# Expert stages whose tiles stay in PSUM, with a pair of experts interleaved on the partitions

**Profile.** The page is one execution under the profiler, slowest core; times in us unless marked ns, Lnnn a source line. Parts: engine busy times, 40 slices in busy tenths (PEclk is TensorE's granted clock), DMA queues, the critical chain, the costliest instruction groups (busy, mean ns, idle before and its releaser), DMA issues. The chain is left out here.

```text
span 2385.8 us, 50677 instructions
## 1 busy us (share of the span) xinstructions
PE 1873.4 (79%) x16799; PEld 1167.7 (49%) x16806; DVE 1893.2 (79%) x3977; ACT 1354.8 (57%) x3451; POOL 546.9 (23%) x490
## 2 busy tenths in 40 slices
PE   6999787576688887585899999995777686774987
PEld 5999633454333333364333333334455354443775
DVE  4444579788799998587899999997777877886776
ACT  5666467334354544553777777775455554653555
POOL 1000143000355553101455555550000000000000
PEclk7555689788699999797999999997988887885785
DMA  2000095100365662000999999980000000000000
GB/s 73 4 4 4 11 191 118 37 1 0 82 143 132 140 135 50 15 1 11 205 202 202 201 202 202 204 181 15 14 0 13 13 0 13 13 0 28 2 1 19
DMA packets 53549, 172.00 MB, mean 72 GB/s; under 512 B 9136, under 2 KB 34352, under 8 KB 36784
## 3 DMA queue, kind: packets, MB, share of 16 engines
q1 hardware_dynamic: 52272, 168.40, 31.8%
q10 hardware_dynamic: 1152, 1.90, 0.3%
HBM read 165.75 MB, written 2.95 MB: 71 GB/s over the span
## 5 line engine op out<-in xcount | busy, mean ns | idle before, releaser
L810 ACT ACTIVATE m_hwhi<-m_hw 128x512 f16<-128x512 f32 x523 | 326.9, 625 | 209.9 <-DVE m_hw L855 209.8
L836 DVE TENSOR_TENSOR m_hwlo<-m_hw,m_hwhi 128x512 f16<-128x512 f32 x362 | 395.9, 1094 | 0.2
L816 ACT ACTIVATE m_h<-ps 128x512 f32<-128x512 f32 x520 | 308.9, 594 | 74.3 <-PE ps L774 62.7
L747 POOL TENSOR_TENSOR m_hwlo<-m_hw,m_hwhi 128x512 f16<-128x512 f32 x167 | 231.7, 1388 | 456.4 <-ACT m_hwhi L810 407.0
L855 DVE TENSOR_TENSOR m_hw<-m_h,m_comb 128x512 f32<-128x512 f32 x388 | 316.1, 833 | 20.0 <-DMA m_comb<-m_shares 11.3
L780 PE MATMUL ps<-m_hwhi,m_whi 128*128 128x512 f16 x532 | 204.8, 385 | 87.7 <-DVE m_hwlo L836 87.2
L774 PE MATMUL ps<-x_hi,m_whi 128*128 128x512 f16 x652 | 248.9, 382 | 5.2 <-ACTq L805 5.2
L774 PE MATMUL ps<-x_lo,m_whi 128*128 128x512 f16 x652 | 248.8, 382 | 0.0
L774 PE MATMUL ps<-x_hi,m_wlo 128*128 128x512 f16 x652 | 248.6, 381 | 0.0
L780 PE MATMUL ps<-m_hwlo,m_whi 128*128 128x512 f16 x532 | 203.0, 382 | 0.0
L780 PE MATMUL ps<-m_hwhi,m_wlo 128*128 128x512 f16 x532 | 202.8, 381 | 0.0
(11 more groups left out here) (423 smaller groups left out, 4655.9 us busy)
## 6 DMA issues: line engine op xcount, KB each, us to landing
m_comb<-m_shares SPq DMA_DIRECT2D x256, 512.0 KB, 6.4
m_stage<-in_m_w SPq DMA_DIRECT2D x97, 128.0 KB, 6.0
m_stage<-in_m_w SPq DMA_DIRECT2D x33, 192.0 KB, 6.1
lj_w<-in_lj_w SPq DMA_DIRECT2D x6, 768.0 KB, 4.3
lq_w<-in_lq_w SPq DMA_DIRECT2D x1, 1536.0 KB, 5.9
la_w<-in_la_w SPq DMA_DIRECT2D x1, 1280.0 KB, 5.4
rn_rows<-in_L_attn_rows SPq DMA_DIRECT2D x4, 256.0 KB, 4.0
rn_xs<-rn_xn_hi SPq DMA_DIRECT2D x32, 32.0 KB, 2.0
```

Source lines behind the costliest of these rows:

```text
L747: nc.gpsimd.tensor_tensor(hw_lo[:, slot, :], hw[:, n, :], hw_hi[:, slot, :], ALU.subtract)\
L810: nc.scalar.activation(hw_hi[:, k % HB, :], hw[:, n, :], ACT.Copy).then_inc(hi_done, 1)
L816: nc.scalar.activation(h[:, k % 2, :], gate_bank(k), func).then_inc(act_done, 1)
L836: nc.vector.tensor_tensor(hw_lo[:, slot, :], hw[:, n, :], hw_hi[:, slot, :], ALU.subtract)\
```

**Timings so far.**

| what | value |
|---|---|
| median of three runs | 2384.19 us |
| profiled execution, its own time | 2387.65 us |
| its span in the trace | 2385.8 us |
| TensorE matmul busy | 1873.4 us (79%) |
| VectorE busy | 1893.2 us (79%) |
| ScalarE busy | 1354.8 us (57%) |
| GpSimd busy | 546.9 us (23%) |
| moved by DMA | 172.00 MB |

**Task.**

```python
# _L0_ffn_ref: 8 experts of width 256, top 2
h = jax.nn.gelu(jnp.einsum('td,edf->etf', tokens, w1), approximate=False)
out_all = jnp.einsum('etf,efd->etd', h, w2)                    # weighted by softmax of the top 2
# _L1_ffn_ref: 64 experts of width 64, top 6, and a shared one of width 128; gated
h = jax.nn.silu(jnp.einsum('th,eih->eti', x, eg_w)) * jnp.einsum('th,eih->eti', x, eu_w)
routed = jnp.einsum('eti,ehi,te->th', h, ed_w, comb)
# _L2_ffn_ref: 160 experts of width 64, top 8, and a shared one of width 64; not gated
h1 = jax.nn.silu(jnp.einsum('th,eih->eti', x, w_gate))
routed = jnp.einsum('eti,ehi->th', h1 * combine.T[:, :, None], w_down)
```

**Patch.** Tiles between the hidden product and the low part are no longer written to SBUF: ScalarE and VectorE write their results over the bank they read. Ungated stages use four such banks in turn (NB = 4), gated ones three, with one bank for the product that goes through the function, whose result goes to `h`. Only the tiles whose low part GpSimd makes are weighted into an SBUF tile (`hw_pool`). The low part on VectorE runs one tile behind the weighting instead of two. The two experts of a unit alternate on the partitions (the weights are laid out so), and one DMA of 64 times two rows brings the shares where two of 64 times one row did. The first body is written out by itself, so the tiles of zeros that it was fed, and the down products on them, go. GpSimd makes one of four low parts where not gated, two of four where gated, as before.

```diff
-    bodies = U // UB
-    assert bodies * UB == U
-    AHEAD = 2 if gated else 4
-    LAG = 4
+    LAG = NQ
     HB = 2 * UB
+    NB = 3 if gated else 4
     ON_POOL = (1, 3) if gated else (1,)
     ON_DVE = tuple(n for n in range(NQ) if n not in ON_POOL)
     ps = S.psum
     acc = [ps[:, n, :] for n in range(NQ)]
...
-    h, hu, hw = sb("h", [P, 2, QW], F32), sb("hu", [P, 2, QW], F32), sb("hw", [P, 4, QW], F32)
+    h = sb("h", [P, 2, QW], F32) if gated else None
+    hw_pool = sb("hwp", [P, NQ, QW], F32)
+    hw_hi, hw_lo = sb("hwhi", [P, HB, QW], F16), sb("hwlo", [P, HB, QW], F16)
     warm = sb("warm", [P, 1], F32)
-    hw_hi, hw_lo = sb("hwhi", [P, HB, QW], F16), sb("hwlo", [P, HB, QW], F16)
...
-    def gate_bank(k):
-        return ps[:, 4 + (2 * (k % 2) if gated else k % 4), :]
-
-    def up_bank(k):
-        return ps[:, 5 + 2 * (k % 2), :]
-
-    def wait_low(engine, u, n):
-
-        if n in ON_POOL:
-            engine.wait_ge(lo_pool, u * len(ON_POOL) + (ON_POOL.index(n) + 1))
-        else:
-            engine.wait_ge(lo_dve, u * len(ON_DVE) + (ON_DVE.index(n) + 1))
+    def bank(k):
+        return ps[:, 8 - NB + k % NB, :]
+
+    def acted(k):
+        return h[:, k % 2, :] if gated else bank(k)
+
+    def weighted(k):
+        return hw_pool[:, k % NQ, :] if k % NQ in ON_POOL else bank(k)
+
+    def fixed(unit, per, more):
+        return unit * per + more
+
+    def each_body(engine, body):
+
+        body(fixed, lambda each: each, True)
+        with engine.Fori(0, U // UB - 1) as j:
+            body(lambda unit, per, more: j * (UB * per) + ((UB + unit) * per + more),
+                 lambda each: j * each + 2 * each, False)
+
+    def wait_low(engine, at, k):
+
+        s, n = k // NQ, k % NQ
+        lo, own = (lo_pool, ON_POOL) if n in ON_POOL else (lo_dve, ON_DVE)
+        engine.wait_ge(lo, at(s, len(own), own.index(n) + 1))
...
+            def spread(row, s):
+                many = 2 if halves else 1
+                sp.dma_start(comb[:, s, :], route.rows[bass.ds(row, many)].unsqueeze(0)
+                             .broadcast_to([P // many, many, N])).then_inc(comb_got[s], 16)
+
             for s in range(UB):
-                sp.wait_ge(split_done, s + 1)
                 sp.dma_start(stage[:, s, :], weights[s]).then_inc(slot_got[s], 16)
             sp.wait_ge(route.stored, 16 * len(route.turns))
             for s in range(1 if halves else 0, UB):
-                for half in range(2):
-                    row = 2 * (s - 1) + half if halves else s // 2
-                    sp.dma_start(comb[half * 64:half * 64 + 64, s, :], route.rows[row:row + 1].broadcast_to([64, N]))\
-                        .then_inc(comb_got[s], 16)
-            with sp.Fori(0, bodies - 1) as j:
+                spread(2 * (s - 1) if halves else s // 2, s)
+            with sp.Fori(0, U // UB - 1) as j:
                 for s in range(UB):
-                    sp.wait_ge(split_done, j * UB + (UB + s + 1))
+                    sp.wait_ge(split_done, j * UB + (s + 1))
                     sp.dma_start(stage[:, s, :], weights[bass.ds(j * UB + (UB + s), 1)]
                                  .rearrange("u p c -> p (u c)")).then_inc(slot_got[s], 16)
-                    sp.wait_ge(hw_done, j * (4 * UB) + (4 * UB + 4 * s + 4))
-                    for half in range(2):
-                        row = j * (2 * UB) + (2 * (UB + s - 1) + half) if halves else j * (UB // 2) + (UB + s) // 2
-                        sp.dma_start(comb[half * 64:half * 64 + 64, s, :],
-                                     route.rows[bass.ds(row, 1)].broadcast_to([64, N])).then_inc(comb_got[s], 16)
+                    sp.wait_ge(hw_done, j * (NQ * UB) + (NQ * s + NQ))
+                    spread(j * (2 * UB) + 2 * (UB + s - 1) if halves else j * (UB // 2) + (UB + s) // 2, s)
...
-            nc.gpsimd.memset(w_hi[:, UB - 1, :], 0.0)
-            nc.gpsimd.memset(w_lo[:, UB - 1, :], 0.0)
-            nc.gpsimd.memset(hw[:], 0.0)
-            nc.gpsimd.memset(hw_hi[:], 0.0)
-            nc.gpsimd.memset(hw_lo[:], 0.0).then_inc(zeroed, 1)
-            pool.wait_ge(zeroed, 1)
-            pool.sem_inc(split_done, UB)
             if halves:
-                nc.gpsimd.memset(comb[:, 0, :], 1.0).then_inc(comb_got[0], 32)
...
-            with pool.Fori(0, bodies) as j:
+            def body(at, turn, first):
                 for s in range(UB):
-                    u = j * UB + s
-                    pool.wait_ge(down_done, j * (4 * UB) + 4 * s + LAG)
-                    pool.wait_ge(slot_got[s], j * 16 + 16)
+                    if not first:
+                        pool.wait_ge(down_done, at(s - UB, NQ, NQ))
+                    pool.wait_ge(slot_got[s], turn(16))
                     pool.sem_inc(split_start, 1)
                     nc.gpsimd.tensor_copy(w_hi[:, s, :], stage[:, s, :]).then_inc(split_hi, 1)
-                    pool.wait_ge(split_hi, u + 1)
+                    pool.wait_ge(split_hi, at(s, 1, 1))
                     nc.gpsimd.tensor_tensor(w_lo[:, s, :], stage[:, s, :], w_hi[:, s, :], ALU.subtract)\
                         .then_inc(split_done, 1)
                     for n in ON_POOL:
-                        low(u, n, (4 * s - 4 + n) % HB)
+                        if not first or s > 0:
+                            low(at, NQ * (s - 1) + n)
+
+            each_body(pool, body)
             for n in ON_POOL:
-                low(U, n, (4 * U - 4 + n) % HB)
+                low(fixed, NQ * (U - 1) + n)
...
-            def down(s, n, slot):
+            def down(k):
                 for a, b in ((w_hi, hw_hi), (w_hi, hw_lo), (w_lo, hw_hi)):
...
-            with pe.Fori(0, bodies) as j:
-                for s in range(UB):
-                    pe.wait_ge(split_done, j * UB + (s + 1 + UB))
-                    for n in range(NQ):
-                        k = 4 * s + n
-                        kk = j * (4 * UB) + k
-                        pe.wait_ge(act_done, kk + (5 - AHEAD))
-                        product(gate_bank(k), slice(0, P), s, n).then_inc(gate_done, 1)
-                        if gated:
-                            pe.wait_ge(hu_done, kk + 1)
-                            product(up_bank(k), slice(P, 2 * P), s, n).then_inc(up_done, 1)
-                        wait_low(pe, j * UB + s, n)
-                        down((s - 1) % UB, n, (k - LAG) % HB)
-            for n in range(NQ):
-                wait_low(pe, U, n)
-                down(UB - 1, n, (4 * U - 4 + n) % HB)
+                    last = nc.tensor.matmul(acc[k % NQ], a[:, k // NQ % UB, COLS - P:COLS], b[:, k % HB, :], start=False,
+                                            stop=False, skip_group_check=True)
+                last.then_inc(down_done, 1)
+
+            def body(at, turn, first):
+                for k in range(NQ * UB):
+                    s, n = k // NQ, k % NQ
+                    if n == 0:
+                        pe.wait_ge(split_done, at(s, 1, 1))
+                    if gated:
+                        if not first or k > 0:
+                            pe.wait_ge(act_done, at(s, NQ, n))
+                        product(ps[:, 4, :], slice(0, P), s, n).then_inc(gate_done, 1)
+                    if not first or k >= NB:
+                        gone = k - NB
+                        if gone % NQ in ON_POOL:
+                            pe.wait_ge(hw_done, at(gone // NQ, NQ, gone % NQ + 1))
+                        else:
+                            wait_low(pe, at, gone)
+                    if gated:
+                        product(bank(k), slice(P, 2 * P), s, n).then_inc(up_done, 1)
+                    else:
+                        product(bank(k), slice(0, P), s, n).then_inc(gate_done, 1)
+                    if not first or k >= LAG:
+                        wait_low(pe, at, k - LAG)
+                        down(k - LAG)
+
+            each_body(pe, body)
+            for k in range(NQ * (U - 1), NQ * U):
+                wait_low(pe, fixed, k)
+                down(k)
...
-            nc.scalar.activation(warm[:], hw[:, 0, 0:1], func)
-
-            def high(k, n):
-                nc.scalar.activation(hw_hi[:, k % HB, :], hw[:, n, :], ACT.Copy).then_inc(hi_done, 1)
-
-            with act.Fori(0, bodies) as j:
-                for k in range(4 * UB):
-                    kk = j * (4 * UB) + k
-                    act.wait_ge(gate_done, kk + 1)
-                    nc.scalar.activation(h[:, k % 2, :], gate_bank(k), func).then_inc(act_done, 1)
-                    act.wait_ge(hw_done, kk + 4 * UB)
-                    high(k - 1, (k - 1) % 4)
+            def high(k):
+                nc.scalar.activation(hw_hi[:, k % HB, :], weighted(k), ACT.Copy).then_inc(hi_done, 1)
+
+            def body(at, turn, first):
+                for k in range(NQ * UB):
+                    s, n = k // NQ, k % NQ
+                    act.wait_ge(gate_done, at(s, NQ, n + 1))
```

(161 more changed lines are left out.)

**Outcome.**

| | before | after |
|---|---|---|
| median, four runs each | 2385.94 us | 2267.09 us |
| lowest to highest | 2383.55 to 2390.29 | 2263.75 to 2269.29 |
| span of the profiled execution | 2385.8 us | 2264.8 us |
| VectorE busy | 1893.2 us | 1687.6 us |
| GpSimd busy | 546.9 us | 388.3 us |

A forecast was written before the change was run, and what follows sets the result against it. VectorE was taken to set the pace in the expert stages. Gains of 43 us (gated), 39 (ungated) and 5 (zero work) sum to 87 us, so 2297 us; the prediction given was 2293 us, range 2266 to 2330.

The forecast's parts named there:

- What bounds the kernel before: Expert stages: VectorE sets the pace, 5.8 us a unit in `m2`, 4.8 its own work, the rest a clash with GpSimd.
- The gated stage, 43 us forecast: 33 gated units fall from 9.1 to 7.75 us, TensorE becoming the limit: 33 x 1.3 = 43 us gained.
- The ungated stages, 39 us forecast: 97 ungated units gain 0.4 us each rather than 0.6, held by the DMA engines: about 39 us.
- second wall: Ungated stages: DMA engines, 93% busy at 202 GB/s, give 217 GB/s when full, so a unit needs 5.4 us.
- this way out: Ungated stages: reading two rows in turn loads the DMA engines less, so the matmul bound gives 2275 us; no separate chance.
- The first unit's zero work, 5 us forecast: First unit's products on zeroed tiles go, 12 matmuls in each of three stages: some 5 us gained.
- The way to slower: Paired-row transfer a fifth slower: 97 units lose 1.0 us each, about 2435 us; slower by over 0.2% given 0.05.

**Why the time fell, and by more than forecast.**

The main cause: before, VectorE set the pace in the three expert stages, and between a fifth and a quarter of its time there went to waiting for GpSimd where both had SBUF operands (for a unit, 128 hidden columns, it was busy 5.8 us against 4.5 after the change in the ungated stages, 8.8 against 6.6 in the gated one). The change took that wait away, and TensorE's matmuls, full to 100.00 of 100 us, now set the pace. With every tile put back in SBUF and all else of the change kept, the kernel took 2340.3 us against 2267.1; with GpSimd's work then cut to one column an instruction it took 2265.3. The change also takes the clash away in a second manner, by the order of VectorE's work, and in the gated stage that alone was enough for most of the gain.

The forecast was 2293 us with a range of 2266 to 2330, and 2267.1 lies 1 us inside it. It summed 87 us of gain where 119 came. One term was too small, and the width of the range only just covered it; that is luck.

**What bounds the kernel before: right.** It was read as VectorE at 5.8 us a unit, 4.8 of them its own work and the rest a clash with GpSimd, inferred from one instruction that reads PSUM and keeps its 676 ns while others of its size averaged 1.09 us. Afterwards the low parts average 680 ns and VectorE needs 87 of 100 us. Its own work was put a little too high: an instruction of 0.70 us that starts at 1304.33 is followed by the next at 1304.94, so they overlap, and a unit keeps VectorE busy for 4.5 us, not 4.8 (6.6 in the gated stage, not 6.8). That changed nothing, since TensorE's 5.15 and 7.75 us lie above both.

The Trainium skill states this rule in SBUF — State Buffer, section "Who interferes with whom": a VectorE instruction with two SBUF inputs contends with a GpSimd instruction that reads SBUF, one with at most one SBUF input, outside the 2-port modes, does not, and the loser blocks fully. The runs agree: 1.65 us beside GpSimd with both operands in SBUF, 0.68 with one in PSUM. The one of 1.65 us began while GpSimd's was under way and ended 0.56 us after it, so it did most of its own 0.68 us of work only then.

**The gated stage, 43 us forecast: the size was right, the reason incomplete.** It gained 45.7 us and its unit fell to 7.75 us, as computed. But the forecast put all of it down to operands in PSUM and passed over a line of the diff: VectorE's low part moved from two tiles behind the weighting to one. That line alone, in the kernel before, took the stage from 308.1 to 275.3 us and the whole kernel to 2351.8 us (2388.3 for the kernel before in the same series), since GpSimd's low part then runs beside the product that already read PSUM. With that order in place, PSUM operands are worth the last 11 us of the stage (273.6 to 262.4 with all else equal). PSUM operands with the old order were not run, so they may well have brought the whole gain by themselves: the two remedies overlap, and the order is shown to be enough for most of it, not to be needed.

**The ungated stages, 39 us forecast: too low, and this is the step that failed.** The forecast took the DMA engines as a second wall: 93% busy at 202 GB/s, so 217 GB/s when full, so 5.4 us a unit and 0.4 us gained by each of 97 units. A unit took 5.15 us and gained about 0.66: 64 us instead of 39, which is most of what the sum missed. With their starts and ends the two stages gained 71.1 us. The 217 GB/s were no ceiling of the engines but went with two transfers that span 64 partitions each. One transfer over 128 partitions runs at 224 GB/s with the engines 0.62 busy, from which about 360 GB/s when full may be estimated; no run filled the engines that way. The forecast named this way out, with 2275 us for it, and held it less likely. The page of the profile before could have told: the weights of one later stage come to all 128 partitions in a single transfer of 1,536 KB that lands in 5.9 us, which is 267 GB/s with its start-up time in it, more than the supposed ceiling.

```profile
lq_w<-in_lq_w SPq DMA_DIRECT2D x1, 1536.0 KB, 5.9
```

The arithmetic of the wall itself was sound. With the two 64-partition transfers put back alone, the kernel took 2294.0 us, its DMA engines full at 215 GB/s and a unit in 5.44 us. No run parts the span of a transfer from the number of transfers. But from 1200 to 1300 us the traces have 5,179 packets for 20.15 MB before and 5,665 for 22.82 MB after, about as many for each MB, while the engines' share fell from 0.92 to 0.63: each packet took longer, an estimated 0.29 us against 0.18, and there were not more of them.

The Trainium skill's SBUF — State Buffer, section "Door 1: The DMA port swizzle", says that the partitions which a transfer reaches set how many of the 16 ports it can use, and that adding 64 to the partition switches to the other of a cluster's two ports; it gives 436 GB/s for all ports and about 218 for partitions 0 to 63. The measured 215 to 217 GB/s for two transfers over 64 partitions each agree with the second figure; no run here reaches the first.

**The transfer by itself is worth nothing before and 27 us after.** Put alone into the kernel before, it cut the engines' busy share from 0.93 to 0.56 and left the time alone (2384.9 us beside 2387.7 for the kernel before in the same series, ratio of the runs 0.9991, interval 0.9974 to 1.0008), since VectorE set the pace. It pays only once the wait for GpSimd is gone.

**The first unit's zero work, 5 us forecast,** was not measured by itself. By the forecast's own figures it is 12 matmuls in three stages at 0.215 us, which makes 7.7 us and not 5. The steady units account for some 109 of the 117 us that the three stages gained, so about 7 are left for all starts and ends. How much of that is the zero work stays open.

**The way to slower,** a paired-row transfer a fifth slower, went the other way: it loads the engines by 40% less (0.93 to 0.56).

**What to carry to other kernels.**

Where VectorE and GpSimd work side by side, look for VectorE instructions of one size with two durations; give the long ones an operand in PSUM, or order them so that GpSimd's piece falls beside one that reads PSUM already. The reordering is one line and was worth 37 us here, alone in the kernel before (2351.8 against 2388.3 us). Before a DMA busy share is taken for a wall, see how many partitions each transfer spans and whether some other transfer of the same kernel runs faster; and judge such a fix in the kernel where the earlier limit is gone.

**What the runs showed of the hardware that was not expected.**

- The clash holds both engines. GpSimd's cast of 128x256 took 860 ns beside VectorE's SBUF work and 397 ns beside its PSUM work; with its instructions cut to one column in a kernel with all tiles in SBUF, its weight subtraction still averaged 621 ns in `m2`. One of them, of 0.64 us, started 0.10 us after a VectorE weighting and ended 0.05 us after it; another in `m1`, started beside the product that reads PSUM, took 0.19 us.
- Writing a VectorE product over the PSUM bank that it reads costs little: 699 ns, against 691 ns into SBUF.
- The busy share of the DMA engines can read over 1: 1.04 at 215 GB/s. At 0.93 and 202 GB/s they already were near it, yet a transfer of another shape brought the same bytes at 0.56.
- The granted clock of the first 300 us, in which nothing was changed, was 0.57 in the profiled run before and 0.97 in the one after, with TensorE busy for 262.00 and 261.61 us. It did not tell in the time there.
